# Query stores moved behind the attention's first loads, and the last key chunk loaded by the attention stage

**Trace summary.** One profiled execution on the slowest core, in us unless ns is written; L12 is line 12 of the kernel. 1 busy time (PEld: TensorE's weight loads), 2 busy tenths in 40 slices (PEclk: granted clock), 3 DMA queues, 4 the chain that ended last, 5 costly groups with the idle time before them and its releaser, 6 DMA issues. The chain is left out here.

```text
span 2757.3 us, 38775 instructions
## 1 busy us (share of the span) xinstructions
PE 2503.9 (91%) x14444; PEld 1215.9 (44%) x14444; DVE 1849.6 (67%) x3073; ACT 1388.6 (50%) x1575; POOL 260.6 (9%) x248
## 2 busy tenths in 40 slices
PE   7996999999999999999885999788884997999998
PEld 4771222222222222222252555364553775666666
DVE  2554888888888888888647999464653664434663
ACT  1335999999999999999501111103311121223211
POOL 2220000000000000000020000032024112522000
PEclk8998999999999999999997999898987999999999
DMA  2213000000110000000103110000021000000000
GB/s 67 69 46 100 9 9 8 9 9 9 34 45 9 9 9 9 9 9 1 62 0 108 46 46 15 1 1 1 1 70 10 2 2 5 3 2 3 8 23 31
DMA packets 55105, 62.40 MB, mean 23 GB/s; under 512 B 19234, under 2 KB 45090, under 8 KB 54434
## 3 DMA queue, kind: packets, MB, share of 16 engines
q1 hardware_dynamic: 50594, 59.23, 6.8%
q0 software_dynamic: 4352, 1.06, 0.8%
HBM read 42.99 MB, written 17.27 MB: 22 GB/s over the span
## 5 line engine op out<-in xcount | busy, mean ns | idle before, releaser
L645 ACT ACTIVATE program_residual<-attention_s_ps,attention_neg_bound 128x1024 f32<-128x1024 f32 x684 | 712.2, 1116 | 37.7 <-PE attention_s_ps L563 20.6
L563 PE MATMUL attention_s_ps<-attention_q_stack,k_stacks 128*128 128x512 f16 x2048 | 521.3, 383 | 32.0 <-DMA attention_q_stack<-qk_scratch 23.6
L563 PEld LDWEIGHTS attention_s_ps<-attention_q_stack,k_stacks 128*128 128x128 f16 x2048 | 158.6, 98 | 514.6 <-ACT program_residual L645 242.5
L645 ACT ACTIVATE attention_probs<-attention_s_ps,attention_neg_bound 128x1024 f32<-128x1024 f32 x340 | 356.6, 1115 | 18.4 <-PE attention_s_ps L563 9.7
L575 PE MATMUL attention_o_ps<-program_residual,v_all 128*32 128x512 f32 x2736 | 329.0, 598 | 0.0
L669 DVE TENSOR_TENSOR attention_quad_sums<-attention_half_sums 128x1024 f32<-128x1024 f32 x256 | 313.6, 1225 | 8.8
L662 DVE TENSOR_TENSOR attention_half_sums<-program_residual 128x1024 f32<-128x1024 f32 x172 | 204.5, 1220 | 50.4 <-ACT program_residual L645 50.4
L662 DVE TENSOR_TENSOR attention_half_sums<-attention_probs,program_residual 128x1024 f32<-128x1024 f32 x172 | 204.5, 1219 | 42.8 <-ACT program_residual L645 42.8
L662 DVE TENSOR_TENSOR attention_half_sums<-program_residual,attention_probs 128x1024 f32<-128x1024 f32 x168 | 199.7, 1219 | 42.1 <-ACT attention_probs L645 42.1
L575 PE MATMUL attention_o_ps<-attention_probs,v_all 128*32 128x512 f32 x1360 | 163.5, 598 | 0.0
L2581 PE MATMUL dense_hidden_ps<-graph_normed,experts_w_sb 128*128 128x512 f32 x320 | 152.5, 602 | 10.1 <-ACT dense_hidden L2607 8.8
(11 more groups left out here) (447 smaller groups left out, 3232.2 us busy)
## 6 DMA issues: line engine op xcount, KB each, us to landing
k_stacks<-qk_scratch SPq DMA_DIRECT2D x64, 128.0 KB, 3.0
attention_q_stack<-qk_scratch SPq DMA_DIRECT2D x64, 128.0 KB, 3.1
expert_raw<-in_edges SPq DMA_DIRECT2D x16, 512.0 KB, 4.9
qkv_x_in<-in_x SPq DMA_DIRECT2D x8, 512.0 KB, 3.9
qk_scratch<-qkv_k_parts SPq DMA_DIRECT2D x32, 128.0 KB, 2.0
program_residual<-in_x SPq DMA_DIRECT2D x1, 4096.0 KB, 13.3
keys_scratch<-expert_key_chunk SPq DMA_DIRECT2D x8, 512.0 KB, 3.0
experts_w_sb<-in_ew SPq DMA_DIRECT2D x2, 2048.0 KB
```

The costliest lines, as they stand in the source:

```text
L563: mm = nc.tensor.matmul(s_ps[:, n % AHEAD, i], kst[:, j, t * P:(t + 1) * P], qst[:, G % 2, j], start=True, stop=True)
L645: nc.scalar.activation(slot(n), s_ps[:, n % AHEAD], ACT.Exp, bias=nbias[:, h:h + 1], scale=1.0 / (QS * KS)).then_inc(exp_done, 1)
```

**Starting point.**

| | before |
|---|---|
| time, median of 3 runs (lowest to highest) | 2764.61 us (2755.9 to 2774.12) |
| the profiled execution: time / span | 2759.16 us / 2757.3 us |
| PE / DVE / ACT busy over the span | 2503.9 / 1849.6 / 1388.6 us |
| 215 to 220 us: PE, DVE and ACT busy; granted clock; DMA share | 0.00 each; 0.50; 0.85 |
| 225 to 230 us: PE, DVE and ACT busy; granted clock; DMA share | 0.00 each; 0.50; 1.03 |
| 280 to 300 us: PE / DVE / ACT busy; granted clock | 20.00 / 17.31 / 19.56 us; 1.00 |
| first and last start of a score matmul (L563) | 233.8 and 1347.5 us |

**Task.**

```python
qkv = jnp.einsum('oc,bcs->bos', w_qkv, xf)
q, k, v = (qkv[:, 0], qkv[:, 1], qkv[:, 2])      # each [b, heads, d, hw], then swapped to [.., hw, d]
q = _l2norm(q)
k = _l2norm(k)
attn = jnp.einsum('bhsd,bhtd->bhst', q, k) * temperature[None]
attn = jax.nn.softmax(attn, axis=-1)
out = jnp.einsum('bhst,bhtd->bhsd', attn, v)
...
out = jnp.einsum('oc,bchw->bohw', w_proj, out)
x = x + out
```

**Modification.**

`qparts` now lies in the memory of `attn`, which is opened ahead of the qkv stage. The qkv stage's queue stores the first 512 query columns of the first head half as soon as their parts are ready, ahead of the last key chunk, and it ends once the last key chunk is stored. The attention's queue loads the queries of group 0, then the last key chunk, then the temperatures, and then stores the rest of the queries (3.8 MB). TensorE waits for seven key chunks at the start and for the last one at score 56; VectorE's first write to `attn` waits for the query stores.

```diff
 def qkv_stage(nc, a, small, qk_dram, qparts, v_sb, kst, landed, ...)
-        qparts = m.sb("q_parts", [P, 2, 2, N], F16)
...
-            store_k(NCH - 1)
+            sp.wait_ge(high_ready, 4 * (NCH - 1) + 2)
+            sp.wait_ge(low_ready, 4 * (NCH - 1) + 3)
             for part in range(2):
                 sp.dma_start(qk_dram[0, part, :, 0:CH], qparts[:, 0, part, 0:CH]).then_inc(landed["q_first_stored"], 16)
+            store_k(NCH - 1)
             sp.wait_ge(k_stored, 64 * NCH + 1)
-            load_k(NCH - 1)
-            for part in range(2):
-                sp.dma_start(qk_dram[0, part, :, CH:N], qparts[:, 0, part, CH:N]).then_inc(landed["q_stored"], 16)
-            for part in range(2):
-                sp.dma_start(qk_dram[1, part], qparts[:, 1, part]).then_inc(landed["q_stored"], 16)
...
 def attention_stage(nc, temp, qk_dram, qparts, v_sb, kst, landed, res, attn, ident)
             sp.wait_ge(landed["q_first_stored"], 33)
             load_q(0)
+            last = slice((NCH - 1) * CH, NCH * CH)
+            for j in range(4):
+                sp.dma_start(kst[32 * j:32 * j + 32, :, last],
+                             qk_dram[2, j % 2, :, last].rearrange("(h r) c -> r h c", r=DH)).then_inc(landed["k_last_loaded"], 16)
             sp.dma_start(tb[:], temp.rearrange("(a h) -> a h", a=1).to_broadcast([P, HEADS])).then_inc(temp_loaded, 16)
+            for part in range(2):
+                sp.dma_start(qk_dram[0, part, :, CH:N], qparts[:, 0, part, CH:N]).then_inc(landed["q_stored"], 16)
+            for part in range(2):
+                sp.dma_start(qk_dram[1, part], qparts[:, 1, part]).then_inc(landed["q_stored"], 16)
             sp.wait_ge(landed["q_stored"], 65)
             load_q(1)
...
                 if n % 64 == 0:
                     pe.wait_ge(q_loaded[G % 2], 64 * (G // 2 + 1))
+                if n == U * (NCH - 1):
+                    pe.wait_ge(landed["k_last_loaded"], 16 * 4 + 1)
...
-            pe.wait_ge(landed["k_loaded"], 16 * 4 * NCH + 1)
+            pe.wait_ge(landed["k_loaded"], 16 * 4 * (NCH - 1) + 1)
...
             def divide(G):
                 dve.wait_ge(t_ready, G + 1)
                 dve.wait_ge(rden_done, G + 1)
+                if G == 0:
+                    dve.wait_ge(landed["q_stored"], 65)
```

More of the change, by code:

```diff
@@ L114, in _, with qkv_stage @@
                                pattern=[[-1, P]], channel_multiplier=1).then_inc(filled, 1)
-def qkv_stage(nc, a, small, qk_dram, v_sb, kst, landed, ones_mean, block_ones, ident):
+def qkv_stage(nc, a, small, qk_dram, qparts, v_sb, kst, landed, ones_mean, block_ones, ident):
     temp = a["temp"]
@@ L167, in qkv_stage @@
         high_ready, low_ready = m.sem("high_ready"), m.sem("low_ready", start=2)
-        v_ready, v_copied, k_stored = m.sem("v_ready"), m.sem("v_copied"), m.sem("k_stored")
+        v_ready, v_copied, k_stored = m.sem("v_ready"), m.sem("v_copied"), landed["k_stored"]
         block = s.enter_context(nc.Block())
@@ L477, in _, with attention_stage @@
                 chunk(NCH - 2 + b, b, b == 0)
-def attention_stage(nc, temp, qk_dram, v_sb, kst, landed, res, attn, ident):
+def attention_stage(nc, temp, qk_dram, qparts, v_sb, kst, landed, res, attn, ident):
     J = HEADS // 2
@@ L2789, in program @@
         res = m.sb("residual", [P, KC, N])
-        landed = {name: m.sem(name) for name in ("k_loaded", "q_first_stored", "q_stored")}
+        landed = {name: m.sem(name) for name in ("k_loaded", "k_stored", "k_last_loaded", "q_first_stored", "q_stored")}
         with nc.sbuf_tensor("v_all", [P, HEADS, NT, DH], F32) as v_sb, \
                 nc.sbuf_tensor("k_stacks", [P, HEADS // 2, N], F16) as kst:
-            qkv_stage(nc, a, small, qk_dram, v_sb, kst, landed, ones_mean, block_ones, ident)
             with nc.sbuf_tensor("attn", [P, 16 * KC, C], F32) as attn:
-                attention_stage(nc, a["temp"], qk_dram, v_sb, kst, landed, res, attn, ident)
+                qparts = attn[:].rearrange("p r c -> p (r c)").bitcast(F16).rearrange("p (g t n) -> p g t n", g=2, t=2)
+                qkv_stage(nc, a, small, qk_dram, qparts, v_sb, kst, landed, ones_mean, block_ones, ident)
+                attention_stage(nc, a["temp"], qk_dram, qparts, v_sb, kst, landed, res, attn, ident)
                 projection_stage(nc, a["x"], small, attn, res)
```

**Outcome.** New time over old: 0.995, so faster.

| | before | after |
|---|---|---|
| time, median (lowest to highest), 20 runs each | 2765.06 us (2755.9 to 2778.56) | 2751.9 us (2742.79 to 2766.91) |
| ratio after to before, 95% interval | | 0.995 (0.9935 to 0.9966) |
| the profiled execution: time / span | 2759.16 / 2757.3 us | 2744.69 / 2743.0 us |
| last key stores issued | 212.40 us | 209.43 us |
| first exponential starts | 236.19 us | 221.57 us |

The kernel became faster by 0.50% (0.34 to 0.65%), some 13 us. The gap between the issue of the last key stores and the first exponential is the yardstick from here on, since it does not depend on when the qkv stage came to its end. It shrank by 11.65 us, and neither of the two stretches behind it differs by more than 0.3 us between the two profiles.

What follows compares the result with a forecast made beforehand. DMA engines and their issue order were taken to set the pace before the first exponential; its start moving from 236.19 to near 225.7 us, 10.5 us earlier, shifts everything behind it, giving 2754 us, 8 in 10 between 2744 and 2765 us.

Steps and rivals of the forecast that it cites:

- The fallback of 6.3 us: Temperature load ahead of the first exponential: if landing still took 6.3 us instead of 3, the gain would be 7.2 us.
- 10.5 were forecast: Start of the attention: first exponential near 225.7 us instead of 236.19 us, 10.5 us earlier.
- land long before their waits: Attention: moved stores, last key chunk (needed some 60 us on) and group 1 queries (70 us on) cause no waiting.
- a lower granted clock in the stages behind: TensorE-bound stages behind: slightly lower clock takes the gain back, ending near 2770 us; slower by over 1% given 0.02.

**Why the prediction was right.**

The main cause of the measured outcome: 3.8 MB of query stores stood in the one transfer queue ahead of the two loads that the first exponential needs, the queries of the first group and the 4 KB of temperatures. With both ahead of the stores, the gap between the issue of the last key stores and the first exponential fell from 23.79 to 12.14 us. With the stores alone put back it was 22.35 us and the kernel took 2765.54 us, against 2765.06 before and 2751.9 after; with the temperatures alone put behind the stores it was 21.13 us. So the stores ahead of both loads cost 10.21 of the 11.65 us, and ahead of the temperatures alone 8.99. The queries alone behind the stores were not run. An estimate from two profiles: with the stores ahead the first score came 19.35 us behind the key stores, and from the first score through ScalarE's table load to the exponential it is 2.38 us (220.95 to 223.33 us with the last key chunk put back), so the gap would be about 21.7 us.

Point by point:

- That the DMA engines and their issue order set the pace here, and that everything behind the first exponential shifts with it: right. From the first to the last exponential 1113.0 us passed before and after, and from there to the end 1408.1 and 1408.4 us.
- That the query loads are issued 4.3 us behind the key stores, in 1.9 us, and land 9.1 us behind them: right. It was 4.22 us and 1.73 us, and the first score, which waits for them, came at 9.38 us. Before it was at 21.40 us. Of the 12.02 us between, 6.18 come from the earlier issue (10.40 to 4.22 us) and 5.84 from the shorter way from the first issue to the score (11.00 to 5.16 us), with the stores no longer ahead: the four issues took 4.80 us then and 1.73 now, and the slowest query load took 8.8 us to land before and at most 3.9 us after.
- That the temperatures are issued 8.1 us behind the key stores and land in about 3 us: they were issued at 7.89 us and landed in 3.8 us. The estimate, half of the 6.3 us seen before, was 0.8 us short. The fallback of 6.3 us was too pessimistic for a load ahead of the stores, and directly behind them it would have been too optimistic: there the load took 9.4 us.
- That the exponential starts 2.25 us behind the landing of the temperatures, as before: this step failed. It was 0.45 us (landed at 221.12 us, exponential at 221.57 us). The 2.25 us of before were not time that the temperatures need. They held ScalarE's table load of 1.28 us, and that is released by the first score, as the timeline of the kernel before shows:

```profile
233.80 2.72 PE L563 MATMUL attention_s_ps<-attention_q_stack,k_stacks 128*128 128x512 f16 x6 [23.58 <-DMA attention_q_stack<-qk_scratch]
233.99 0.17 DVE L699 TENSOR_SCALAR attention_temp_neg<-attention_temp_all 128x8 f32<-128x8 f32 x1 [21.66 <-DMA attention_temp_all<-in_temp]
...
234.89 1.28 ACT L645 ACT_TABLE_LOAD   x1 [23.29 <-PE attention_s_ps L563]
...
236.19 2.12 ACT L645 ACTIVATE program_residual<-attention_s_ps,attention_neg_bound 128x1024 f32<-128x1024 f32 x2
```

Before, the first score and VectorE's first operation on the temperatures came within 0.2 us of each other, so the distance could be taken from either. After, the score came 2.35 us earlier than that operation (218.81 and 221.16 us), and the table load was over when the bound was ready. With the temperatures moved behind the stores the table load still came 1.09 us behind the start of the first score, at 220.16 us, some 10 us ahead of the temperatures: that shows on which of the two it hangs. In the sum the misses oppose each other: +0.8 us for the landing, -1.8 us for this step and -0.2 us for the issue, so the gap shrank by 11.65 us where 10.5 were forecast. That the two sizes were off in opposite directions is luck.

- That the last key chunk, the stores and the next queries land long before their waits: right. Over the whole attention TensorE's scores waited for a transfer once, for 11.6 us ahead of the first score, and VectorE reached its wait for the stores only at 311.1 us, when they had been in place since 230.84 us at the latest, the time at which the queue that waits for them went on. Putting the last key chunk back in its early place gained nothing either: the gap was 1.7 us longer (13.87 us), and the kernel took 2751.5 us, no different from 2751.9.
- That a lower granted clock in the stages behind could take the gain back: in single executions it can. With the last key chunk put back, the profiled execution took 2761.18 us although its gap was 13.87 us; from the last exponential to the end it had 1423.1 us at a clock of 0.92, against 1408.4 us at 0.93 in the kernel after. Over 20 runs each it did not, and the ratio of 0.995 (0.9935 to 0.9966) contains the forecast 0.996 (2754 over 2765).

The gap accounts for 11.65 us and the medians differ by 13.2 us. The interval of the ratio, 9.4 to 18.0 us, holds both, so the times ask for no further cause. The two profiled executions differ by 14.47 us, since in the one after the key stores also came 2.97 us sooner, at a granted clock of 0.98 over the first 205 us against 0.94; the forecast counted on no such gain. The new place of the query parts, with every transfer in its old order, gave 2763.29 us, ratio 1.0009 (0.9982 to 1.0036), and a gap of 24.28 us: no gain from it shows, though the interval leaves room for up to 5 us.

The Trainium skill's page "DMA: Bandwidth & Descriptors", section "Queues, rings and completion order", has it that each DMA engine takes the descriptors of one ring in ring order. The traces agree: the same 4 KB load took 3.8 us ahead of the stores and 9.4 us directly behind them, where it landed as they ended, at 230.2 us.

The Trainium skill's page "ScalarE: Activation LUTs", section "What ACT_TABLE_LOAD costs", gives about 1283 ns for the load and about 1380 ns of drain. The trace has the 1283 ns, but no drain of that length shows: with the last key chunk put back, the load started 1.09 us behind the start of the first score (220.95 and 222.04 us), ran for 1.28 us, and the exponential started at 223.33 us. ScalarE had been idle for 13.37 us before that load, so what a switch costs between two busy stretches is not shown here.

**What to carry to other kernels.**

Where one queue serves two stages, the bulk stores that nobody awaits go behind everything that the next stage's first instruction needs, the smallest load included: look at each operand of that instruction and when it lands. Before reusing the distance between two events from a trace, check which of them really releases the other; of two things that run side by side before, the other may end last after. A gain of this size is best read from the stretch in the trace, since it is within the spread of single runs.

**What the runs showed of the hardware that was not expected.**

- A load of 4 KB took 3.7 or 3.8 us with the stores behind it, 6.3 to 6.7 us with other loads between it and the stores ahead, and 9.4 us directly behind them. It was the same load each time, and only its place in the queue differed.
- The queue's own issue is slower while the stores are being moved: four query loads took 1.73 us to issue ahead of the stores, and 4.78 to 4.80 us behind them. Busy DMA engines alone do not do it: in the kernel before, the queries of group 1, issued once the stores had landed, took 1.73 us with the DMA share (the mean busy share of the 16 engines) at 1.06 and 218 GB/s, where the slow issues had 1.02 and 430 GB/s. The cause stays open.
- The program's untouched parts vary from execution to execution. The last key stores were issued between 209.43 and 214.99 us in the six profiles, with the granted clock of the first 205 us at 0.98 in the four earliest and at 0.94 in the other two (2.4 GHz is 1.00). From the last exponential to the end it was 1408.1, 1408.2 and 1408.4 us in three of them and 1412.1, 1419.0 and 1423.1 us in the others. The last two had a granted clock of 0.92 there, the other four 0.93. That spread of 15 us in code that no kernel changed is larger than the change's gain.
